# A gated cross-attention block with its scores on array tiles laid out by DMA, and V stationary

## The edit

- Query scores: one fp32 matmul on a tile of 32 rows and 64 columns of the array for each batch and head group, and one bf16 matmul for the maxima. They fill four PSUM banks that also serve the transposes and the projections.
- DMA copies q and k from compact tiles to the masked places, which are zeroed once. The high and low parts go away.
- weighted_values keeps V (18 columns) stationary; its transposed result is copied to SBUF and transposed back. The gate is folded into Wv and the bias of V is added to x.
- Maxima are split in two bf16 parts before their transpose. ScalarE adds the bias of q and spreads V.
- Layer norm runs three groups ahead and the projections two. In feed-forward, the sum of squares over four chunks is two additions in place of one reduction. Matmuls on the identity (keep_busy) stand in the first steps. Start, hand-over to the feed-forward and last stores are reordered.

Of the functions below only the new lines are shown, since the old ones stand above; unchanged lines are kept.

```diff
-    VC = 2 * D + 1
-    VW = 3 * VC
-    VB_W = (HP + 2) * VC
+    VC = D + 1
+    VP = 32
+    BG = 2 * GP
...
-        k_hin, k_low = sb("k_hin", [P, UP, HQ, 64], F32R), sb("k_low", [P, UP, HQ, 64])
-        q_hi = [sb(f"q_hi{i}", [P, UP, HQ, HJ, 64], F32R) for i in range(2)]
-        q_lo = [sb(f"q_lo{i}", [P, UP, HQ, HJ, 64], F32R) for i in range(2)]
-        k_hi = [sb(f"k_hi{i}", [P, UP, HQ, UB, 64], F32R) for i in range(2)]
-        k_lo = [sb(f"k_lo{i}", [P, UP, HQ, UB, 64], F32R) for i in range(2)]
-        v_b = [sb(f"v_b{i}", [P, GP, 2, VB_W]) for i in range(2)]
-        exp_sb = [sb(f"exp_sb{i}", [P, GP, 2]) for i in range(2)]
-        nmax = sb("nmax", [P, 2, HQ, UB])
-        nmaxT = [sb(f"nmaxT{i}", [64, 2 * P], BF16) for i in range(2)]
-        prob_pair = sb("prob_pair", [P, 2, HP, P])
-        prob = [prob_pair[:, i] for i in range(2)]
-        pv = [sb(f"pv{i}", [P, UP, HP, 2, VC]) for i in range(2)]
+        qm = [sb(f"qm{i}", [P, UP, HQ, HJ, 64], F32R) for i in range(2)]
+        km = [sb(f"km{i}", [P, UB, UP, HQ, 64], F32R) for i in range(2)]
+        v_b = [sb(f"v_b{i}", [P, BG * HP * 2 * VC]) for i in range(2)]
+        exp_sb = [sb(f"exp_sb{i}", [P, BG, 2]) for i in range(2)]
+        nmax = sb("nmax", [P, 2, UB, HQ])
+        nmax_hl = sb("nmax_hl", [P, 2, UB, 2, 16], BF16)
+        nmaxT = [sb(f"nmaxT{i}", [P, 2 * P], BF16) for i in range(2)]
+        prob = sb("prob", [P, UB, HP, S])
+        oT_sb = sb("oT_sb", [P, TOK])
...
-        ps_m, ps_s, ps_t, ps_o = ps("ps_m"), ps("ps_s"), ps("ps_t"), ps("ps_o")
+        ps_q, ps_s, ps_o = ps("ps_q", 4), ps("ps_s"), ps("ps_o")
+        ps_m, ps_t = ps_q[:, 0:1024], ps_q[:, 1024:2048]
...
+            def spread(g, parity):
+                sp.wait_ge(s_q32, g + 1)
+                for j in range(HJ):
+                    sp.dma_start(qm[parity][j::HJ, :, :, j, :].rearrange("p u a s -> p (u a) s").bitcast(F32),
+                                 q32[j::HJ].rearrange("p u a s -> p (u a) s")).then_inc(d_qm[parity], 16)
+                sp.wait_ge(s_k32, g + 1)
+                for b in (range(3, UB) if isinstance(g, int) and g == 0 else range(UB)):
+                    rows = slice(32 * b, 32 * b + 32)
+                    sp.dma_start(km[parity][rows, b].rearrange("p u a s -> p (u a s)").bitcast(F32),
+                                 k32[rows].rearrange("p u a s -> p (u a s)")).then_inc(d_km[parity], 16)
+            def feed(g, parity):
+                if known(g, 0, GROUPS - 2):
+                    load(g + 2, parity)
+                if isinstance(g, int) and g < 2:
+                    sp.wait_ge(s_zero[g], 2)
+                spread(g, parity)
+            load(0, 0)
+            load(1, 1)
+            groups(sp, feed, GROUPS, tail=4)
...
+            def spread_v(g, parity, half):
+                act.wait_ge(s_v_ps, g * 2 + half + 1)
+                if isinstance(g, int) and g < 2 and half == 0:
+                    act.wait_ge(s_vones, g + 1)
+                need(act, s_pv_ps, g * 4 - 8 + half * 2 + 2)
+                at = half * UB * HP * 2 * VC
+                bank = ps_s[:, 512:1024] if isinstance(g, int) and g == 0 and half == 1 else ps_s[:, 0:512]
+                for c in range(2):
+                    rows = slice(64 * c, 64 * c + 64)
+                    last = act.copy(v_b[parity][rows, at:at + UB * HP * 2 * VC].rearrange("p (m c e) -> p m c e", c=2, e=VC)[:, :, c, 0:D],
+                                    bank[rows, 0:UB * HP * D].rearrange("p (m d) -> p m d", d=D))
+                last.then_inc(s_vb, 1)
+            def copy_values(u):
+                act.wait_ge(s_pv_ps, u * UP + UP)
+                need(act, s_o_ps, u)
+                act.copy(oT_sb[:, :], ps_o[:, 0:TOK]).then_inc(s_oT, 1)
+            def exponentials(g, parity, unit):
+                u = g * 2 + unit
+                act.wait_ge(s_st, u + 1)
                 for b in range(UB):
...
+                    if b == 2 and not (isinstance(u, int) and u == 0):
+                        copy_values(u - 1)
+                    if b % 2 == 0:
+                        need(act, s_pv_ps, u * UP - UP + b // 2 + 1)
+                    cols = exp_sb[parity][:, unit * UB + b, :]
+                    act.activation(prob[:, b].rearrange("p n s -> p (n s)"), ps_q[:, 512 * b:512 * b + 512], ACT.Exp,
                                    scale=cols[:, 0:1], bias=cols[:, 1:2]).then_inc(s_prob, 1)
...
+            def split_maxima(u):
+                dve.wait_ge(s_max, u * HQ + HQ)
+                need(dve, s_nmaxT_ps, u)
+                dve.tensor_copy(nmax_hl[:, :, :, 0, 0:HQ], nmax[:, :, :, :]).then_inc(s_hi, 1)
+                dve.wait_ge(s_hi, u + 1)
+                dve.tensor_tensor(nmax_hl[:, :, :, 1, 0:HQ], nmax[:, :, :, :], nmax_hl[:, :, :, 0, 0:HQ], ALU.subtract).then_inc(s_hl, 1)
+            def take_maxima(u, buf):
                 dve.wait_ge(s_nmaxT_ps, u + 1)
...
+                need(dve, s_st, u - 1)
+                dve.tensor_copy(nmaxT[buf][:, :], ps_s[:, 512:512 + 2 * P]).then_inc(s_nmaxT, 1)
             def normalise(u, buf):
...
+                dve.wait_ge(s_o_ps, u + 1)
+                got = ps_o[:, TOK:2 * TOK].rearrange("p (t n w) -> p t n w", t=UP, n=HP)[:, :, :, 0:2 * VC].rearrange("p t n (c e) -> p t n c e", c=2)
+                dve.reciprocal(rden[buf][:, :, :, :], got[:, :, :, :, D]).then_inc(s_rden, 1)
                 dve.wait_ge(s_rden, u + 1)
                 need(dve, s_x1, u - 1)
...
+                for t in range(UP):
+                    last = dve.tensor_tensor(attn[buf][:, t].rearrange("p c n d -> p n c d"), got[:, t, :, :, 0:D],
+                                             rden[buf][:, t, :, :].unsqueeze(3).to_broadcast([P, HP, 2, D]), ALU.mult)
                 last.then_inc(s_attn, 1)
...
                 dve.wait_ge(f_sq, g + 1)
                 need(dve, f_ss, g)
-                dve.tensor_reduce(sq_sum[:, :], sq[:, :, :].rearrange("p c n -> p n c"), AX.X, ALU.add).then_inc(f_sqs, 1)
+                dve.tensor_tensor(sq_pair[:, :, :], sq[:, 0:2, :], sq[:, 2:4, :], ALU.add).then_inc(f_sqp, 1)
+                dve.wait_ge(f_sqp, g + 1)
+                dve.tensor_tensor(sq_sum[:, :], sq_pair[:, 0, :], sq_pair[:, 1, :], ALU.add).then_inc(f_sqs, 1)
...
+            def project_v(g, parity, half, bank=0):
+                for b in range(UB):
+                    for c in range(2):
+                        last = pe.matmul(ps_s[64 * c:64 * c + 64, 512 * bank + 64 * b:512 * bank + 64 * b + 64], cT[parity][:, half, b, :],
+                                         wvT[:, c].rearrange("p n e -> p (n e)"), start=True, stop=True)
                 last.then_inc(s_v_ps, 1)
             def key_scores(g, parity, unit, a):
                 u = g * 2 + unit
...
+                if a == 0:
+                    pe.wait_ge(s_vb, u + 1)
+                elif a == 1:
+                    need(pe, s_nmaxT, u)
                 else:
                     pe.wait_ge(s_max, u * HQ + a - 1)
                 dst = ps_s[:, 512 * (a % 2):512 * (a % 2) + 512]
                 for h in range(2):
                     last = pe.matmul(dst[:, 256 * h:256 * h + 256],
...
+                                     qm[parity][:, unit, a, 2 * h:2 * h + 2, :].rearrange("p j s -> p (j s)"), km[parity][:, :, unit, a, :],
+                                     start=True, stop=True)
                 last.then_inc(s_s, 1)
             def transpose_maxima(u):
...
+                pe.wait_ge(s_hl, u + 1)
                 for h in range(2):
...
+                    last = pe.matmul(ps_s[:, 512 + P * h:512 + P * h + P], nmax_hl[:, h].rearrange("p b i a -> p (b i a)"), ident_b[:, :],
+                                     start=True, stop=True)
                 last.then_inc(s_nmaxT_ps, 1)
...
+            def query_scores(g, parity, unit):
                 u = g * 2 + unit
                 pe.wait_ge(s_nmaxT, u + 1)
...
+                need(pe, s_prob, u * UB)
+                tiles = [(b, c) for c in range(2) for b in range(UB)]
+                for half in range(2):
+                    for b, c in tiles:
+                        rows, a = slice(32 * b, 32 * b + 32), 2 * c + half
+                        pe.matmul(ps_q[64 * c:64 * c + 64, 512 * b + 256 * half:512 * b + 256 * half + 256],
+                                  km[parity][rows, b, unit, a, :].bitcast(F32), qm[parity][rows, unit, a].rearrange("p j s -> p (j s)").bitcast(F32),
+                                  start=True, stop=False)
+                    for b, c in tiles:
+                        rows, a = slice(32 * b, 32 * b + 32), 2 * c + half
+                        last = pe.matmul(ps_q[64 * c:64 * c + 64, 512 * b + 256 * half:512 * b + 256 * half + 256],
+                                         pick[rows, a, :], nmaxT[unit][rows, :], start=False, stop=True)
+                last.then_inc(s_st, 1)
+            def weighted_values(g, parity, unit, batches):
+                u = g * 2 + unit
```

(166 more changed lines are left out.)

674 lines of the change are left out of this document (293 added, 381 removed).

## What the kernel has to compute

```python
q = proj(layernorm(x), Wq, bq); k = proj(ctx, Wk, bk); v = proj(ctx, Wv, bv)
attn_score = jnp.einsum('bhqd,bhkd->bhqk', q, k) + bias_add      # -1e10 on masked keys
out = jnp.einsum('bhqk,bhkd->bhqd', softmax(attn_score), v)
x = x + tanh(g_xattn) * out
# ternary_linear(x, w): x / rms(x) times the ternary form of w
h = gelu(ternary_linear(layernorm(x), w_up))
x = x + tanh(g_ffn) * ternary_linear(h, w_down)
```

## Baseline

| what | value |
| --- | --- |
| median of 3 runs | 563.85 us (563.33 to 564.09) |
| span of the profiled execution | 562.3 us |
| PE busy | 534.9 us, 95% |
| PE weight loads | 453.4 us, 81% |
| DVE busy | 419.8 us, 75% |
| ACT busy | 342.3 us, 61% |
| POOL busy | 251.8 us, 45% |
| PE busy in 0 to 30 us | 12.34 us, granted clock 0.85 |
| PE busy in 120 to 420 us | 300.00 us, granted clock 1.00 |

### Its profile

How to read it: one execution, slowest core, us unless ns; L and a number is a source line. 1 busy time by engine, 2 the same in 40 slices (tenths; PEclk the granted TensorE clock), 3 DMA queues, 4 the chain that set the end, 5 groups by cost and what they waited for, 6 DMA issues and landing times. The chain is left out here.

```text
span 562.3 us, 13329 instructions
## 1 busy us (share of the span) xinstructions
PE 534.9 (95%) x4568; PEld 453.4 (81%) x4568; DVE 419.8 (75%) x934; ACT 342.3 (61%) x562; POOL 251.8 (45%) x354
## 2 busy tenths in 40 slices
PE   3499999999999999999999999999999999999994
PEld 2378888787888888888878887888888789999993
DVE  5947878787777777787878777777777378888885
ACT  2438576676657574756657675748574666666651
POOL 4521435261616253452617161634146276666633
PEclk9769999999999999999999999999999999999998
DMA  5110101010101101010101011000000001111111
GB/s 149 51 47 2 48 2 48 2 49 0 47 8 39 45 1 47 0 47 0 47 0 47 0 47 35 11 0 0 1 1 2 1 19 40 38 37 37 37 38 58
DMA packets 36874, 15.85 MB, mean 28 GB/s; under 512 B 11184, under 2 KB 36720, under 8 KB 36848
## 3 DMA queue, kind: packets, MB, share of 16 engines
q1 hardware_dynamic: 35008, 15.21, 9.5%
q10 hardware_dynamic: 1840, 0.30, 0.3%
HBM read 11.31 MB, written 4.19 MB: 28 GB/s over the span
## 5 line engine op out<-in xcount | busy, mean ns | idle before, releaser
L460 ACT ACTIVATE prob_pair<-ps_t,exp_sb 128x512 f32<-128x512 f32 x128 | 99.5, 777 | 95.1 <-PE ps_t L936 95.1
L945 PE MATMUL ps_o<-v_b,prob_pair 128*128 128x102 f32 x1024 | 128.1, 272 | 0.0
L681 DVE TENSOR_REDUCE nmax<-ps_s 128x8 f32<-128x512 f32 x128 | 83.9, 685 | 58.6 <-PE ps_s L910 57.6
L945 PEld LDWEIGHTS ps_o<-v_b,prob_pair 128*128 128x128 f32 x1024 | 121.9, 191 | 1.3
L320 POOL TENSOR_TENSOR X<-X,attn 128x256 f32 (+1 forms) x32 | 23.4, 732 | 190.6 <-DVE attn L703 190.6
L932 PE MATMUL ps_t<-q_hi,k_hi 128*128 128x256 f32 x256 | 95.8, 374 | 1.1 <-DVE nmaxT L691 1.1
L933 PE MATMUL ps_t<-q_hi,k_lo 128*128 128x256 f32 x256 | 72.8, 284 | 0.0
L934 PE MATMUL ps_t<-q_lo,k_hi 128*128 128x256 f32 x256 | 72.3, 282 | 0.0
L936 PE MATMUL ps_t<-nmaxT,pick 64*128 64x256 bf16 x256 | 72.1, 282 | 0.0
L932 PEld LDWEIGHTS ps_t<-q_hi,k_hi 128*128 128x128 f32 x256 | 48.4, 189 | 25.2 <-issue 2.5
L835 DVE TENSOR_REDUCE sq_sum<-prob_pair 128x512 f32<-128x2048 f32 x16 | 60.2, 3762 | 1.8 <-ACT prob_pair L541 1.8
(11 more groups left out here) (132 smaller groups left out, 914.2 us busy)
## 6 DMA issues: line engine op xcount, KB each, us to landing
X<-in_x SPq DMA_DIRECT2D x16, 256.0 KB, 2.8
ctx_in<-in_ctx SPq DMA_DIRECT2D x16, 256.0 KB, 3.0
out<-ctx_in SPq DMA_DIRECT2D x16, 256.0 KB, 2.2
mask_rep<-in_mask_BxS_ik SPq DMA_DIRECT2D x32, 64.0 KB, 2.9
wu_in<-in_L_ffn_w_up SPq DMA_DIRECT2D x1, 256.0 KB, 7.9
wd_in<-in_L_ffn_w_down SPq DMA_DIRECT2D x1, 256.0 KB, 8.6
w_in<-in_L_xattn_Wq ACTq DMA_DIRECT2D x1, 64.0 KB, 3.3
w_in<-in_L_xattn_Wk ACTq DMA_DIRECT2D x1, 64.0 KB, 3.1
```

What stands on the lines that cost most here:

```text
L460: act.activation(prob[pair][:, 4 * t:4 * t + 4, :].rearrange("p a n -> p (a n)"), ps_t[:, 512 * t:512 * t + 512], ACT.Exp, scale=cols[:, 0 ...
L681: dve.tensor_reduce(nmax[:, :, a, :], ps_s[:, 512 * (a % 2):512 * (a % 2) + 512].rearrange("p (h b s) -> p h b s", h=2, b=UB), AX.X, ALU.m ...
L945: last = pe.matmul(ps_o[:, P * n:P * n + 2 * VW], prob[pair][:, n, :], v_b[parity][:, unit * UP + pair, :, VC * n:VC * n + VW], start=True ...
```

## Forecast, written ahead of the run

TensorE was taken to bound the kernel. Interlocked with a new serial chain, groups would take 16.5 us, 146 us less in all; start and feed-forward give 14 us: 563.85 - 146 - 14 = 404 us, range 375 to 442 us.

## Timing with the edit

New time over old: 0.6678, so faster.

The changed kernel takes 376.52 us (375.41 to 376.95, 4 runs) beside 563.84 us in the same comparison: a ratio of 0.6678, 95% interval 0.6667 to 0.6689, 187.3 us less. Some executions of a kernel fall into a slower state; the ratios leave these out, which here is only the run of 552.76 us with stationary probabilities.

What follows compares the result with a forecast made beforehand.

Steps and rivals of the forecast that it cites:

- the main step: Attention groups, TensorE: query scores are the largest removed piece, 12.2 us a group, replaced by about 3.3 us on tiles.
- TensorE's sum: Attention groups: 25.6 - 12.2 - 6.5 + 3.3 + 2.9 + 1.0 = 14.1 us of TensorE a group.
- Scores: Attention groups, TensorE: 1.2 to 2.1 us a unit, about 3.3 us a group, if row tiles run together.
- V stationary: Weighted values, TensorE: 6.5 us a group becomes 128 passes of 64 columns, estimated at 2.9 us.
- Back transposes: Attention groups, TensorE: eight transposes of the weighted values add about 1 us a group.
- Masks by DMA: VectorE and ScalarE lose splitting and masking, whose place DMA takes; no separate time was given.
- the two limits: Attention groups: TensorE's 14.1 us and the serial chain's 13 to 15 us interlock, giving 16.5 us a group.
- serial handovers: Attention groups: scores take four banks, wait for the previous unit's exponentials and share banks; 13 to 15 us.
- the start value: Attention groups before the change: one group of four pairs takes about 25.6 us.
- Start and feed-forward: Reordered start, earlier feed-forward and shorter square sum give about 14 us; feed-forward stays bound by TensorE.
- The rival: Attention groups: row and column tiles do not overlap, about 39 us a group, kernel about 780 us; slower 0.04.
- a fallen clock in the new gaps: New gaps: a falling granted clock would cost less than tiles that do not overlap.

## Looking back

### Why the prediction was right

The prediction was 404 us, and 376.5 us were measured, only 1.5 us inside the fast edge of its range of 375 to 442 us. The direction and the main step held. The gain was forecast at 160 us and measured at 187.3 us, and two errors partly cancel in that: the groups gave 35 us more than foreseen, the start and the feed-forward 7 us less.

**The main cause.** The query scores were taken from full-array matmuls to 32-row tiles that run in the array together. A group's score block fell from 12.2 us (16 sets at 0.76 us) to 2.8 us (two at 1.38 us), 150 us over 16 groups. The counter-test is the same kernel with the same passes spread over all 128 rows: the block rises to 6.05 us a unit and the kernel to 510.3 us. Taking the row groups away thus costs 134 us, beside a whole gain of 187 us. It is not that a small pass is quicker by itself: one pass lasts 0.374 us on 32 rows and 0.379 us on 128, its weight load 0.131 and 0.137 us, but the passes stand 0.029 us apart in place of 0.173 us. The Trainium skill, TensorE: Matmul & The Clock Gate, Part 3, The mechanism, says that weight loads overlap with running matmuls only when the row group differs. These traces agree that passes in different row groups overlap: 16 of them took 0.46 us, 16 over all rows 2.77 us. They do not show the word "only": passes over all rows that change the column half with every product (128 x 64 stationary, one column moving) stood 0.035 us apart, while a weight load of that shape lasts 0.138 us.

**Each term of TensorE's sum.** Scores: about 3.3 us a group foreseen, 2.8 us measured. Values with V stationary: 2.9 us foreseen, 128 passes at 0.020 us each or 2.6 us measured. Back transposes: 1.0 us foreseen, 0.7 us measured (four in 0.36 us to the next matmul, twice). The sum was 14.1 us; TensorE was busy 165.98 of 180 us, 13.5 us of a 14.6 us group.

**V stationary.** It was priced as a saving of 3.6 us a group before its back transposes (6.5 to 2.9 us). With the probabilities stationary in the new layout and VectorE normalising early enough, the kernel takes 420.2 us, 44 us more. Part of this may be the order of issue, which no run separates: in that kernel 16 passes in a row lie in one column half, at 0.055 us each, while passes of the same stationary shape that alternate between the halves stood 0.035 to 0.045 us apart.

**Masks by DMA.** The step said only that the engines lose this work. It is a part of the gain with a price of its own: with the same copies on ScalarE, the four of k between the exponentials, the kernel takes 403.2 us and ScalarE is busy 161 of 180 us; with the copies in one piece it takes 451.8 us. The prices of the parts add up to more than the gain, 134 + 44 + 27 = 205 us, since each was taken back from a kernel that had the others.

**The step that was mis-sized: how far the two limits interlock.** I took 14.1 us of TensorE and 13 to 15 us of serial handovers to give 16.5 us a group. It came to 14.6 us. The four banks that the scores take did not become a long wait: the longest waits of TensorE in the groups from 100 to 200 us are 0.9 us, and VectorE's maxima and their split, not the exponentials, end most of them (wait, us in total, times, longest us):

```profile
PE ps_s L980 <- DVE nmax L715: 4.8, 7, 0.9
PE ps_s L988 <- DVE nmax_hl L724: 3.2, 7, 0.6
```

The likely reason is the order in the program: key scores, values and back transposes, which need none of those banks, stand between the scores and the transposes and projections that do. That reading of the order was argued from the timeline; it was not isolated by a run. The second part of the error is the start value, 25.6 us a group where the mean over the attention was 26.0 us. Together the groups gained 181.5 us and not 146 us.

**Start and feed-forward.** About 14 us was foreseen, about 7 us came: 3.1 us in the start and 4.0 us from the first feed-forward matmul on. The shorter sum of squares on VectorE (3.77 us as one reduction before, 1.22 and 0.69 us as two additions after) could bring little there, since TensorE was busy 107.88 of 110 us before and 79.99 of 80 us after; what made up the 4.0 us was not isolated by a run. Without the dummy matmuls at the start the kernel takes 381.6 us, so they are worth 5.0 us. In the traces 2.6 us of this lie before the first query scores, most of the 3.1 us that the start gained.

**The rival and the clock.** I priced tiles that do not overlap at all at about 780 us, with a score pass at 0.24 us. Full rows for the scores alone gave 510.3 us, with a pass at 0.173 us; tiles without any overlap were not run. I wrote that a fallen clock in the new gaps would cost less; in the changed kernel there is none to see (1.00 from 60 to 240 us). But it is the closest danger: with stationary probabilities and VectorE normalising after its maxima, TensorE had gaps of up to 1.9 us in every unit, the mean clock was 0.78, and the kernel took 546.4 us. Normalising earlier took the gaps away, with the clock at 1.00 and 420.2 us. So gaps and clock cost 126 us there: less than the rival, as foreseen, but about as much as taking the row groups away.

### What to carry to other kernels

Where a product has a small contraction, here 8 of 128 rows are useful, lay its pieces on different row groups and issue neighbours that differ in the row group; count the distance between passes, not their duration. Then take the laying out away from the engines that have now become the limit, since eight copies of 128x512 a group on ScalarE cost 27 us when well placed and 75 us in one piece. When an edit makes a tuned kernel much slower, look at the granted clock by short stretches before pricing the edit: two calls of VectorE in the wrong place cost 126 us here.

### What the runs showed that was not expected

- With stationary probabilities and VectorE normalising late, a gap of 1.9 us of TensorE was followed by about 6 us at a granted clock of 0.50 with TensorE fully busy, again and again. Not every gap did it: from 40 to 54 us of the same run the clock stayed at 1.00 although TensorE had waited 1.73 us, and in the run with the masked copies between the exponentials it stayed at 1.00 with waits of up to 1.5 us. The Trainium skill, TensorE: Matmul & The Clock Gate, HAM oscillation, tells of a kernel that falls to the lower clock after every wait for a DMA of about 3 to 5 us. These traces agree in the pattern, with a mean clock of 0.83 where TensorE waited up to 4.0 us; the mean of 0.78 came with waits of at most 1.9 us.
- The row of the granted clock is not enough in the first microseconds: it showed 1.00 while the same 32 passes took 1.94 us without the dummy matmuls at the start and 1.08 us with them. The same page, Seeing it yourself, warns that these events are unreliable on this chip; the trace agrees.
- A stationary operand of 128 x 64 with 18 moving columns costs 0.055 us a pass, against 0.020 us for 128 x 18 with 64 moving columns, both as issued here. The narrow side as the stationary one also leaves room for four column tiles. How much of the difference is the shape and how much the order of the column halves was not run.
